# New orders for the work of all five engines in a four-layer transformer-like kernel, with the small networks' weights first in the load queue

## What was changed

The steps of all five lists are put in another order. Nothing is computed otherwise. The fillers of TensorE are 13 matmuls in calls of 2 and 3, where there were 8 in two calls of 4. `up_scaled` takes on the waits that `gate_scaled` has, since it can now come first. The order of many other steps changes by a few places; the cores of the lists are these.

```diff
@@ -421,69 +421,69 @@
                     sp.wait_ge(x_ok[3], t + n + 1)
                     sp.dma_start(d["out"][t * P:(t + 1) * P, cols], x[:, t, cols]).then_inc(out_stored, 16)
 
+            load_networks(0)
+            load_networks(1)
             load_piece(0)
-            load_networks(0)
+            load_small()
+            load_kernels(0)
+            load_x(0)
             load_piece(1)
-            load_small()
-            load_networks(1)
-            load_kernels(0)
+            load_piece(2)
             load_group(0)
+            load_piece(3)
+            load_bias0()
             load_group(1)
-            load_x(0)
-            load_piece(2)
-            load_piece(3)
...
             gate_up_scales_out()
             turn_down(11, 0)
             load_group(13)
+            turn_down(11, 2)
             turn_down(11, 1)
             gate_up_scales_in()
             load_group(14)
-            turn_down(11, 2)
             turn_down(12, 0)
             turn_down(12, 1)
-            load_piece(14)
             turn_down(12, 2)
+            load_piece(15)
             turn_down(13, 0)
             turn_down(13, 1)
             turn_down(13, 2)
-            load_bias3()
+            turn_down(14, 0)
+            load_piece(13)
+            turn_down(14, 1)
+            turn_down(14, 2)
+            turn_products(0)
             down_scales_out()
-            turn_down(14, 0)
-            turn_down(14, 2)
-            load_piece(15)
+            load_piece(14)
             down_scales_in()
-            turn_down(14, 1)
-            turn_products(0)
             turn_products(1)
             turn_products(2)
+            load_bias3()
...
@@ -839,170 +839,170 @@
                                  bias=-OFFSET).then_inc(q2t_ok, 1)
 
             warm_gelu()
+            networks_first_out(0)
+            networks_second_out(0)
+            networks_first_out(1)
             split_high(0)
-            networks_first_out(0)
+            networks_second_out(1)
             split_high(1)
-            networks_second_out(0)
             attention_exps(0)
-            networks_first_out(1)
+            attention_exps(1)
             mixed_bias_high(0)
-            networks_second_out(1)
-            scale_weights(0)
-            warm_exp()
-            context_out()
-            attention_exps(1)
             split_high(2)
             split_high(3)
+            input_high(0, 0)
+            logits_low(0, 0)
+            scale_weights(0)
+            exps(0, 0)
+            scale_weights(1)
...
@@ -1302,6 +1302,10 @@
                                 ALU.mult).then_inc(g_ok, 1)
 
             def up_scaled(c, t):
+                if t == 0 and c == 0:
+                    dve.wait_ge(q_ev, GU_PARTS)
+                if t == 0:
+                    dve.wait_ge(in_scales[c], 16)
                 if c >= 2:
                     after(dve, h_ok, t, NCH, c - 1)
...
             networks_first(0, free=None)
             networks_second(0, free=(net_act[0], 0, 1))
-            attention_logits(0, free=(net_act[0], 0, 2))
-            networks_first(1, free=(att_dve[0], 0, 2))
+            networks_first(1, free=(net_act[0], 0, 2))
+            networks_second(1, free=(net_act[1], 0, 2))
+            warm_up(2)
+            attention_logits(0, free=(net_act[1], 0, 4))
+            warm_up(2)
+            attention_logits(1, free=(att_dve[0], 0, 2))
             turn_attention(0, free=None)
+            warm_up(2)
             repeat_attention(0, free=(att_dve[0], 0, 5))
-            networks_second(1, free=(net_act[1], 0, 2))
-            context(free=None)
-            attention_logits(1, free=(net_act[1], 0, 4))
-            turn_weights(0, 0)
-            turn_weights(0, 1)
+            warm_up(2)
             mix_first(0, free=None)
-            mix_first(1, free=(ctx_ok, 0))
-            warm_up(4)
+            mix_first(1, free=None)
+            warm_up(3)
             turn_attention(1, free=(diag0_ok, 0, 2))
-            warm_up(4)
+            warm_up(2)
             cond_turned(0, 0, free=(att_dve[1], 0, 3))
             repeat_attention(1, free=(att_dve[1], 0, 7))
-            turn_weights(1, 0)
-            turn_weights(1, 1)
+            context(free=(bd_ok, 0, 2))
             hidden_logits(0, 0, free=(rep_ok, 0, 2))
             cond_turned(0, 1, free=(c_lo_ok[0], 0))
             base(0, 0, 0, free=(bd_ok, 0, 1))
             base(0, 0, 1)
             turn_hidden(0, 0, free=(rt[0], 0, RT, 2))
+            turn_weights(0, 0)
             base(0, 0, 2)
...
```

More of the change, by code:

```diff
@@ L591, in _ @@
             diagonal(1)
+            mixed_bias(1)
+            scale_weights_rest(0)
             split_low(4)
+            add_bias(0, 0)
+            diagonal(2)
+            add_bias(0, 1)
+            scale_weights_rest(1)
+            split_low(5)
             scale_weights_rest(2)
-            diagonal(2)
-            add_bias(0, 0)
-            add_bias(0, 1)
             scale_weights_rest(3)
             scale_weights_rest(4)
-            split_low(5)
+            add_bias(0, 2)
             split_low(6)
-            add_bias(0, 2)
+            split_low(7)
             scale_weights_rest(5)
+            split_low(8)
+            split_low(9)
             scale_weights_rest(6)
-            mixed_bias(1)
-            split_low(7)
             scale_weights_rest(7)
-            split_low(8)
             scale_weights_rest(8)
-            split_low(9)
+            scale_weights_rest(9)
+            split_low(10)
             add_bias(1, 0)
-            scale_weights_rest(9)
+            add_bias(0, 3)
             scale_weights_rest(10)
-            split_low(10)
+            scale_weights_rest(11)
             add_bias(1, 1)
-            scale_weights_rest(11)
-            add_bias(1, 2)
             root_mean_square(0)
-            add_bias(0, 3)
+            scale_weights_rest(12)
             split_low(11)
-            add_bias(1, 3)
-            scale_weights_rest(12)
-            scale_weights_rest(13)
             root_mean_square(1)
@@ L852, in _ @@
-            context_out()
-            attention_exps(1)
             split_high(2)
             split_high(3)
+            input_high(0, 0)
[3 more added lines that the diff above has]
+            scale_weights(1)
+            context_out()
             split_high(4)
-            scale_weights(1)
-            input_high(0, 0)
+            hidden_high(0, 0)
+            input_high(0, 1)
+            logits_low(0, 1)
+            phases(0)
             keep_weights(0, 0)
+            exps(0, 1)
@@ L860, in _ @@
+            scale_weights(2)
             keep_weights(0, 1)
             keep_weights(1, 0)
-            logits_low(0, 0)
+            hidden_high(0, 1)
+            split_high(5)
             keep_weights(1, 1)
[L864 to L867, removed]
+            keep_weights(2, 0)
+            warm_exp()
+            phases_high(0)
             scale_weights(3)
-            split_high(5)
-            logits_low(0, 1)
@@ L871, in _ @@
-            keep_weights(2, 0)
+            scale_weights(4)
+            input_high(0, 2)
             split_high(6)
-            exps(0, 1)
+            split_high(7)
+            convolved(0)
+            logits_low(0, 2)
             keep_weights(2, 1)
+            phases(1)
             keep_weights(3, 0)
-            scale_weights(4)
-            phases(0)
-            phases_high(0)
+            scale_weights(5)
+            exps(0, 2)
             keep_weights(3, 1)
+            phases_high(1)
@@ L880, in _ @@
+            split_high(8)
+            scale_weights(6)
+            hidden_high(0, 2)
+            split_high(9)
+            input_high(1, 0)
             keep_weights(4, 0)
             keep_weights(4, 1)
[L882 to L887, removed]
+            convolved(1)
             keep_weights(5, 0)
             keep_weights(5, 1)
-            logits_low(0, 2)
@@ L904, in _ @@
             keep_weights(7, 1)
+            hidden_high(1, 0)
+            input_high(1, 1)
             keep_weights(8, 0)
@@ L907, in _ @@
             keep_weights(9, 0)
[L908 to L911, removed]
+            logits_low(1, 1)
+            mixed_bias_high(1)
+            input_high(0, 3)
+            exps(1, 1)
+            phases(2)
             scale_weights(10)
-            input_high(1, 1)
-            hidden_high(1, 0)
+            logits_low(0, 3)
             keep_weights(9, 1)
+            exps(0, 3)
             keep_weights(10, 0)
-            mixed_bias_high(1)
@@ L933, in _ @@
+            input_high(1, 2)
+            split_high(11)
+            quantised_input(0)
+            logits_low(1, 2)
             scale_weights(12)
-            input_high(1, 2)
+            phases(3)
             whole_weights(12, 0)
+            exps(1, 2)
+            squares(1)
+            phases_high(3)
             whole_weights(12, 1)
[L937 to L940, removed]
+            silu(0, 0)
+            whole_weights(12, 2)
```

(227 more changed lines are left out.)

252 lines of the change are left out of this document (100 added, 152 removed).

## The computation

```python
def cond(x, embedding, W0, b0, W1, b1, W2, b2, weight, bias_k):      # layers 0, 2, 3
    h = gelu(embedding @ W0 + b0, approximate=False)
    h = gelu(h @ W1 + b1, approximate=False)
    att = softmax(h @ W2 + b2, axis=-1)                               # 8 shares a sample
    agg_w = einsum('bk,koi->boi', att, weight[..., 0])
    agg_b = att @ bias_k
    return einsum('boi,bih->boh', agg_w, x) + agg_b[:, :, None]
# ffn of layers 0, 1, 3: x @ W.T + b + low-rank experts chosen by a softmax router
# ffn of layer 2: RMS norm, then
#   q, s = quant_act(x); gate = (q @ Wgq.T) * s * wsg.T; up = (q @ Wuq.T) * s * wsu.T
#   h = silu(gate) * up; q2, s2 = quant_act(h); out = (q2 @ Wdq.T) * s2 * wsd.T
```

## Baseline

| | before |
|---|---|
| time, median of 3 | 159.16 us (158.75 to 159.87) |
| profiled execution, its own time | 160.3 us |
| its span, slowest core (core 2) | 158.6 us |
| spans of the cores | 152.2 to 158.6 us |
| PE busy | 135.8 us (86%) |
| VectorE / ScalarE / GpSimd busy | 120.1 / 102.8 / 75.8 us |
| HBM read | 18.11 MB |

### One profiled run, no edit

One profiled execution on the slowest core, in us unless ns is written; L12 is line 12 of the kernel. 1 busy time (PEld: TensorE's weight loads), 2 busy tenths in 40 slices (PEclk: granted clock), 3 DMA queues, 4 the chain that ended last, 5 costly groups with the idle time before them and its releaser, 6 DMA issues.

```text
span 158.6 us, 2783 instructions; the slowest of 8 cores (152.2 to 158.6 us)
## 1 busy us (share of the span) xinstructions
PE 135.8 (86%) x800; PEld 100.8 (64%) x804; DVE 120.1 (76%) x393; ACT 102.8 (65%) x213; POOL 75.8 (48%) x85
## 2 busy tenths in 40 slices
PE   0358979999999969999998699827999999999992
PEld 0247658789787849777865365613675767568861
DVE  5027949899988499998996999993689996827571
ACT  3386916685999938957877879942664787561210
POOL 5352624848948470340455194650172554296300
PEclk9999999999999999999999999995999999999999
DMA  4999999999860197479869349980130004003003
GB/s 115 204 257 306 287 258 269 329 345 304 120 200 2 35 261 215 112 170 131 164 200 235 94 64 64 141 175 0 33 62 0 0 0 95 2 0 132 0 4 132
DMA packets 21554, 21.88 MB, mean 138 GB/s; under 512 B 11680, under 2 KB 14051, under 8 KB 21539
## 3 DMA queue, kind: packets, MB, share of 16 engines
q1 hardware_dynamic: 21539, 21.70, 57.0%
HBM read 18.11 MB, written 1.06 MB: 121 GB/s over the span
## 4 chain that ended last, share of the span: by engine, by line
PE 50%; DMA 19%; DVE 9%; SPq 8%; ACT 8%; issue 3%; DVEq 0%; ACTq 0%
DMA wd<-whole 7%; PE X L1822 7%; DMA late<-in_wgu 5%; PE X L1677 5%; DMA scales<-wscale_d 4%; PE HB L1737 3%; PE YA L315 3%; PE U L1784 3%; DMA q_t<-late 3%; PE G L1784 3%; PE YA L316 3%; PE YA L317 3%; SPq L373 3%; ACT wgu L718 3%; PE HB L1741 2%
## 5 line engine op out<-in xcount | busy, mean ns | idle before, releaser
L524 POOL TENSOR_TENSOR w_both<-wslot,w_both 128x648 fp32r<-128x648 f32 (+1 forms) x12 | 18.8, 1575 | 14.3 <-ACT w_both L704 14.3
L575 POOL TENSOR_TENSOR late<-gu 128x344 f32<-128x344 f32 x16 | 14.8, 932 | 11.7 <-DVE gu L1310 5.8
L560 POOL TENSOR_TENSOR x<-x,bias 128x512 f32<-128x512 f32 x12 | 15.4, 1297 | 2.8 <-PE X L1677 2.6
L1822 PE MATMUL X<-wd,q_t 128*128 128x512 bf16 (+1 forms) x41 | 11.2, 414 | 3.9 <-DMA q_t<-late 3.8
L1784 PE MATMUL G<-wgu,q_t 128*128 128x344 bf16 x64 | 12.0, 310 | 0.6 <-DVE gu L1301 0.5
L1301 DVE TENSOR_TENSOR gu<-G,wgu_s 128x344 f32<-128x344 f32 x16 | 8.1, 507 | 5.5 <-PE G L1784 4.0
L1784 PE MATMUL U<-wgu,q_t 128*128 128x344 bf16 x64 | 12.0, 310 | 0.2
L581 POOL TENSOR_TENSOR x<-x,late 128x512 f32<-128x512 f32 x4 | 5.1, 1278 | 14.4 <-DVE late L1337 14.4
L817 ACT ACTIVATE gu<-gu,s 128x344 f32<-128x344 f32 x16 | 8.9, 575 | 3.9 <-DVE gu L1301 3.9
L704 ACT ACTIVATE w_both<-wslot 128x648 fp32r<-128x648 f32 (+1 forms) x12 | 8.8, 740 | 3.3 <-DMA wslot<-in_w 3.0
L315 PE MATMUL YA<-w_both,c_hi 128*128 128x512 f32 x24 | 10.9, 453 | 0.0
(11 more groups left out here) (260 smaller groups left out, 418.9 us busy)
## 6 DMA issues: line engine op xcount, KB each, us to landing
wslot<-in_w SPq DMA_DIRECT2D x8, 324.0 KB, 7.4
late<-in_wgu SPq DMA_DIRECT2D x10, 256.0 KB, 6.1
wgu_s<-scales SPq DMA_DIRECT2D x4, 344.0 KB, 9.4
wslot<-in_w SPq DMA_DIRECT2D x4, 328.0 KB, 5.9
wgu_s<-in_wgu SPq DMA_DIRECT2D x5, 256.0 KB, 11.2
x<-in_x SPq DMA_DIRECT2D x4, 256.0 KB, 8.5
wslot<-in_b SPq DMA_DIRECT2D x3, 256.0 KB, 7.9
gu<-in_wgu SPq DMA_DIRECT2D x3, 256.0 KB, 8.1
```

Of the source, the lines that this page charges most:

```text
L524: g.tensor_tensor(lo, wslot[n % WSLOTS][:, 0:w], hi.bitcast(fp32), ALU.subtract).then_inc(w_lo_ok, 1)
L560: g.tensor_tensor(x[:, t, :], x[:, t, :], bias[l][:, :], ALU.add).then_inc(xb_ok[l], 1)
L575: g.tensor_tensor(hh[t % 2][:, c * ICH:(c + 1) * ICH], gu[:, c % 2, 1, :], gu[:, c % 2, 0, :], ALU.mult).then_inc(h_ok, 1)
L1822: last = mm(bank["X3"][:, :], q2_t[0:w, c, :], wd[0:w, c, :], start=(c == 0), stop=(c == IK - 1))
```

## Expected

TensorE was taken to bound the kernel: 159.2 - 2.5 (head) - 3.8 (idle at the transpose) - 1.4 (slow clock) = 151.5 us. With half the middle gain lost to new waits, 154.5, stated as 155.0 us, range 151.5 to 159.5.

## On the chip

The new lists make the kernel faster by 1.8 us, where a gain of 4.2 us was forecast.

The account below looks back on a forecast made before the run.

Parts of the forecast that it names:

- What bounds the kernel: Whole kernel: TensorE sets the pace, busy for 135.8 of 158.6 us, so time can be won only where it waits.
- The direction: Whole kernel: faster by over 1% at chance 0.68, within 1% at 0.18, slower by over 1% at 0.14.
- the transpose's place: Queue near 105 us: the first products' transpose goes ahead of the down scales' DRAM trip instead of behind it.
- the head: Kernel start: gelu reload of 1.28 us and some waits go, first mixing of x at about 18 us; net 2.5 us.
- the term for the transpose: TensorE from 105 us on: about 3.8 us of idle time and 1.4 us of slow clock come off.
- The two places that I named: The start, up to the first mixing of x, and the transpose of the first products: where TensorE mainly waits.
- The fillers lie in waits: Kernel start: the extra filler matmuls of TensorE fall into its waits; no separate cost was given.
- Half of the gain of the transpose comes back as new waits: Behind the transpose: late products and later layer 3 pieces (13, 14) take back half the middle gain, giving 154.5 us.
- The late weight piece of layer 3: Layer 3's first matmuls: piece 14 comes late; with gate and up waits, 7.7 us and 1 more lost, 160 us.
- The sum: Whole kernel: 159.2 - 2.5 - 3.8 - 1.4 = 151.5 us, then 154.5 with new waits; 155.0 us predicted.

Follow-up runs that it names:

- the two edits: Kernel before, with down scales' load moved behind the first transpose of products and GpSimd waiting for layer 1's first weighed hidden rows: 155.48 us, ratio 0.9769.

## Looking back

### Why the prediction was wrong

The main cause of the outcome: the kernel before had two gaps of TensorE, each at times followed by some microseconds at a lower clock, and the new lists close both. One is a gap of 1.5 us near 58 us on all eight cores, where a VectorE operation takes 3.08 us instead of 0.35 beside three GpSimd operations; the other is the wait of up to 3.8 us near 105 us for the transpose of products on the two cores where the scales' trip is slow (6.8 and 6.9 us from the store to the load, 3.6 to 5.1 on the others). With eight cores some core had a clock drop in every run before: 87 of 200 cores before, 9 of 184 after, and the slowest core was such a one in 24 of 25 runs before, in 3 of 23 after. Closing just these two gaps in the old lists, with two moved or added steps, gave 155.48 us against 158.95. Closing the late one alone gave 158.00 against 158.25; closing the early one alone gave 154.72 to 159.39 in four runs, median 158.77. The new lists gain less than that pair of edits, in part at least because they add waits elsewhere: between 50 and 130 us TensorE's waits add up to 2.5 to 4.4 us a core in them and to 2.2 to 2.8 us with the two edits, and a core without a drop needs 153.3 us in them and 152.2 with the two edits.

One thing remains open. Cores 2 and 3 of the kernel before had a third gap, 1.80 and 2.31 us near 87 us behind a late load of down weights, and on core 3 the clock fell to 0.75 and 0.82 in the two stretches of 4 us behind it. In the new lists the same wait is 0.8 us at most. With the two edits, which do not touch it, it was 0.83 us at most in the one trace. How much it has to do with the gain was not tested.

- **What bounds the kernel** (TensorE's pace, with time to win only where it waits): right. It is busy for 137.1 of 154.6 us after.
- **The direction, and that the transpose's place matters:** right. Put back behind the trip of the scales in the new lists, it costs 4.0 us (161.22 against 157.17). That the direction came true owes something to luck: of the two terms of the forecast gain, the head gave 0.2 us on the slowest core and the transpose alone nothing in the old lists.
- **The size of the term for the transpose** (3.8 us of idle and 1.4 us of slow clock off the time): wrong, and the step that failed first. It was read off one core, the slowest. The wait was 3.77 us on core 2 and 2.67 on core 3, and 0 to 0.61 us on the other six. Those six were not fast all the same: three of them had their clock drop at 60 us, behind the gap at 58 us that I had not looked at. With the transpose alone moved, in the old lists, the time stayed (ratio 1.0015).
- **The two places that I named** (head and transpose): the early gap at 58 us was missing, though it is the same 1.5 us on every core and shows in the waits of TensorE. While it was there, closing the wait for the transpose did not shorten the time.
- **The head** (all gelus ahead of all exponentials, first mixing at about 18 us, 2.5 us gained): wrong. The first mixing started at 21.78 us on core 1, the slowest, against 22.00 before; on the others it moved by between 1.9 us earlier and 0.6 us later. The gelu reload did go. But the exponentials stand behind ScalarE's copy of weight piece 1, which waited 2.23 us for its load on core 1. With the exponentials ahead of that copy the table load started at 9.5 to 10.3 us on the odd cores in place of 12.8 to 13.4, and the first mixing at 19.0 to 20.8 us on six cores; on the other two it started at 21.7 and 22.2 us, against 21.8 and 22.0 in the changed kernel, behind a VectorE step that waited 2.7 and 3.1 us for a weight group of layer 2. The time of that kernel (ratio 0.9816) is not clear of the changed kernel's.
- **The fillers lie in waits:** not quite. Without them the first mixing started at 18.2 to 19.4 us, so they do lie on its way. Their price came back, though, since the matmuls are slow without them until about 29 us on core 1, and the time stayed (ratio to before 0.9859 without them, 0.9853 with them).
- **Half of the gain of the transpose comes back as new waits:** right in kind. TensorE idles 3.3 us between 60 and 90 us on core 1 after and 0.5 before, mostly for VectorE at gate and up, in part because their scales arrive late. The late weight piece of layer 3, the other candidate, showed as no wait of TensorE.
- **The sum:** 155.0 us was forecast and 157.49 measured, a gain of 1.8 us instead of 4.2. The range of 151.5 to 159.5 held it. Half of the 5.2 us for the transpose is 2.6, so the sum should have read 154.1 and not 154.5 us, a slip that changes nothing here.

The slow operation of VectorE multiplies two tiles that lie in SBUF, on-chip memory. The Trainium skill, "SBUF — State Buffer", section "Who interferes with whom", says that a VectorE instruction with two SBUF inputs contends with a GpSimd instruction that reads SBUF, and that the port pair which the two share is an exclusive lock. The traces agree with contention: 3.08 us beside GpSimd, 0.35 us once GpSimd waits for it. For VectorE's two-port modes the same section says that whoever issues first has the pair for the whole instruction. Here VectorE's operation lasted through three GpSimd instructions, so it seems to have got no turn in the two changes between them.

The Trainium skill, "TensorE: Matmul & The Clock Gate", section "What's actually happening", says that TensorE's lower clock is its default and that activity lifts it. The traces fit that, though five of the eight cores kept their clock behind the same gap of 1.5 us: granted 0.63 in the 4 us behind the gap of 1.5 us on core 1, 0.65 behind the 3.8 us on core 2, and 1.00 at both places once the gaps are closed.

### What to carry to other kernels

On eight cores the time is set by the unluckiest core, so list every gap of the bounding engine on all cores, and the granted clock behind each, before pricing one from the slowest core. Two gaps that can each make a core late must be closed together: either edit alone may measure as nothing, as here (158.00 and 158.77 us against 158.25), while both together took off 3.5 us (155.48 against 158.95 on another chip). And when a small VectorE operation lasts several times its usual length, look at what GpSimd runs beside it: here one semaphore wait on GpSimd took its 3.08 us to 0.35.

### What the runs showed of the hardware

- Not every gap of a given length drops the clock. The same 1.5 us near 58 us was followed by a drop on three of eight cores in the profile of before (at 60 us on cores 1, 5 and 7) and on cores 2, 3 and 4 with the transpose moved. The changed kernel has a gap of 1.83 us at 81 us on core 7 with the clock at 1.00 behind it, and with the transpose put back behind the trip, waits of 2.36 and 2.37 us on cores 4 and 5 had no drop behind them. What decides it is left open.
- At the start the recorded clock is 1.00, and yet matmuls run slowly: eight 128x128 matmuls took 1.91 us at 19.96 us and again at 25.97 us without fillers, and 1.05 us with them at 22.20. The recorded mean does not show this start, so it has to be read from the durations.
- A VectorE operation beside GpSimd was held through several GpSimd instructions: 3.08 us through three, 3.14 us for two 16x16 operations beside 3.06 us of two. Such waits are counted as busy time of VectorE, so a busy VectorE is not always a working one.
